# Two attention stages: rows of maxima issued inside a step, and projections on fp32 operands

## The edit

Two things. `max_rows` moves on TensorE from the hook after a step to the place after its first part (first attention, two parts) or second part (second attention, four parts); on ScalarE the copy of these rows moves ahead of the second half of the exponentials, and in the second attention the copy `out` of the values accumulator is issued one position later. And `xT`, `aT` and `aw` are single fp32 tiles, so each projection is one fp32 matmul in place of three fp16 ones, VectorE's remainders of `xT` and `aT` go, and the next user of TB waits for ScalarE's copy alone. The remainders of q and k stay. Left out of the diff: removed declarations.

```diff
@@ -88,7 +88,7 @@
         kzw = W0[:].bitcast(F16)[:, 0:KR * HG * T].rearrange("p (r j t) -> p r j t", r=KR, j=HG)
         kzf = w0[:].bitcast(F16).rearrange("p (r j t) -> p r j t", r=KR, j=HG)
         kpat = sb("kpat", [P, HG], F16)
-        aw = sb("aw", [P, 2, 2, 4, D], F16)
+        aw = sb("aw", [P, 2, 4, D])
         brow = sb("brow", [2, 2, 4 * D], F16)
         ones2 = sb("ones2", [2, T], F16)
         wr = sb("wr", [P, 2, E])
@@ -121,7 +121,7 @@
         rs = sb("rs", [P, 2, 2, NT])
         xz = sb("xz", [P, 2, NT])
         xn = sb("xn", [P, NT, D])
-        xT = sb("xT", [P, 2, 2, T], F16)
+        xT = sb("xT", [P, 2, T])
         rst6 = sb("rst6", [P, 2, NT, 6])
         rmv = sb("rmv", [P, 2, NT, 2])
         rve = sb("rve", [P, 2, NT])
@@ -160,7 +160,7 @@
         mxs = sb("mxs", [P, 2, NT, NH])
         rec = sb("rec", [P, NT, HG])
         ao = sb("ao", [P, NT, NH, DH])
-        aT = sb("aT", [P, 2, T], F16)
+        aT = sb("aT", [P, T])
         arena = sb("arena", [P, ARENA])
 
         def view(at, n, dt=F32):
@@ -716,16 +713,16 @@
 
                 def project(n, k, s_done, s_lo):
                     take(s_lo, nth(a, n))
-                    pe.wait_ge(s_xl, nth(a, n))
-                    product(PS[:, TB], lambda i: aw[:, a, i, k], lambda j: xT[:, n % 2, j], last=False)
+                    pe.wait_ge(s_xh, nth(a, n))
+                    mm(PS[:, TB], aw[:, a, k], xT[:, n % 2], start=True, stop=False)
                     bias(PS[:, TB], k, T).then_inc(s_done, 1)
 
                 def values_in(n):
                     take(s_v, nth(a, n))
-                    pe.wait_ge(s_xl, nth(a, n))
+                    pe.wait_ge(s_xh, nth(a, n))
                     for b in range(NT):
                         o = PS[:, TB, b * D:(b + 1) * D]
-                        product(o, lambda i: xT[:, n % 2, i, b * P:(b + 1) * P], lambda j: aw[:, a, j, 2], last=False)
+                        mm(o, xT[:, n % 2, b * P:(b + 1) * P], aw[:, a, 2], start=True, stop=False)
                         ins = mm(o, ones2[:, 0:P], brow[:, a, 2 * D:3 * D], start=False, stop=True)
                     ins.then_inc(s_vp, 1)
 
@@ -737,12 +734,8 @@
                     ins.then_inc(s_ot, 1)
 
                 def hook(t, p):
-                    if p in (0, 4, 8) and valid(t):
-                        max_rows(t, 1 + p // HG)
-                    if p == 12 and valid(t + 1):
-                        max_rows(t + 1, 0)
                     if p == 4 and valid(t + 2):
-                        take(s_xl, nth(a, t + 2))
+                        take(s_xh, nth(a, t + 2))
                         pe.wait_ge(s_pxn, nth(a, t + 2))
                         for k in range(NT):
                             ins = turn(PS[:, TB], xn[:, k], P, ident[:], k * P)
@@ -752,7 +745,7 @@
                     if p == 3 and valid(t - 1):
                         turn_out(t - 1, NG - 1)
                     if p == 5 and valid(t - 1):
-                        take(s_al, nth(a, t - 1))
+                        take(s_ah, nth(a, t - 1))
                         pe.wait_ge(s_ao, group(a, t - 1, NG - 1))
                         for k in range(NT):
                             ins = turn(PS[:, TB], flat(ao[:, k]), P, ident[:], k * P)
@@ -761,10 +754,10 @@
                         turn_out(t, (p - 6) // HG)
                     if p == 7 and valid(t - 1):
                         take(s_res, nth(a, t - 1))
-                        pe.wait_ge(s_al, nth(a, t - 1))
+                        pe.wait_ge(s_ah, nth(a, t - 1))
                         for k in range(NT):
                             o = PS[:, TB, k * D:(k + 1) * D]
-                            product(o, lambda i: aT[:, i, k * P:(k + 1) * P], lambda j: aw[:, a, j, 3], last=False)
+                            mm(o, aT[:, k * P:(k + 1) * P], aw[:, a, 3], start=True, stop=False)
                             ins = mm(o, ones2[:, 0:P], brow[:, a, 3 * D:4 * D], start=False, stop=True)
                         ins.then_inc(s_op, 1)
                     if p == 8 and valid(t + 2):
@@ -792,6 +785,11 @@
                                 maxima(*ahead(t, p), part)
                             if valid(t) and (full or part == 0 or p % HG == HG - 1):
                                 scores(t, p, part)
+                            if part == (1 if full else 0):
+                                if p in (0, 4, 8) and valid(t):
+                                    max_rows(t, 1 + p // HG)
+                                if p == 12 and valid(t + 1):
+                                    max_rows(t + 1, 0)
                         if p == 0 and full and valid(t - 1):
                             values(t - 1, POS - 1)
                         if p < 2 and not full and valid(t - 1):
@@ -931,20 +929,22 @@
                          PS[:, TB].rearrange("p (b c) -> p b c", c=DH), 1 / WS).then_inc(s_v, 1)
 
                 def hook(t, p):
-                    if full and p % HG == HG - 1 and valid(t):
-                        out(t, p // HG)
+                    if full and p and p % HG == 0 and valid(t):
+                        out(t, p // HG - 1)
+                    if full and p == 0 and valid(t - 1):
+                        out(t - 1, NG - 1)
                     if not full and p == 1 and valid(t - 1):
                         out(t - 1, NG - 1)
                     if not full and p in (5, 9, 13) and valid(t):
                         out(t, (p - 5) // HG)
                     if p == 4 and valid(t + 2):
                         eng.wait_ge(s_xt, nth(a, t + 2))
-                        copy(xT[:, t % 2, 0], PS[:, TB]).then_inc(s_xh, 1)
+                        copy(xT[:, t % 2], PS[:, TB]).then_inc(s_xh, 1)
                     if p == 2 and valid(t + 1):
                         values_in(t + 1)
                     if p == 5 and valid(t - 1):
                         eng.wait_ge(s_at, nth(a, t - 1))
-                        copy(aT[:, 0], PS[:, TB]).then_inc(s_ah, 1)
+                        copy(aT[:], PS[:, TB]).then_inc(s_ah, 1)
                     if p == 8 and valid(t + 2):
                         eng.wait_ge(s_q, nth(a, t + 2))
                         if nth(a, t + 2) > 1:
@@ -968,13 +968,13 @@
                             for part in range(HG // 2 if full else 1):
                                 probs(t, p, part)
                         hook(t if p else t - 1, (p - 1) % POS)
-                        if valid(t):
-                            for part in range(HG // 2 if full else 1, HG if full else 2):
-                                probs(t, p, part)
                         if p in (0, 4, 8) and valid(t):
                             max_rows(t, 1 + p // HG)
                         if p == 12 and valid(t + 1):
                             max_rows(t + 1, 0)
+                        if valid(t):
+                            for part in range(HG // 2 if full else 1, HG if full else 2):
+                                probs(t, p, part)
 
             routers(0)
             ffn(0)
@@ -1247,13 +1247,9 @@
 
             def attention_weights():
                 v.wait_ge(s_sp, 2)
-                hi, lo = aw[:, 0, 0].rearrange("p k d -> p (k d)"), aw[:, 0, 1].rearrange("p k d -> p (k d)")
-                link(vec.tensor_scalar(hi, PS[:, TB], WS, None, ALU.mult))
-                vec.scalar_tensor_tensor(lo, PS[:, TB], WS, hi, ALU.mult, ALU.subtract)
-                vec.tensor_scalar(wt32[:, 0:3], wst[:, 1, 0:3], lnwc[:], WS, ALU.mult, ALU.mult)
-                link(vec.tensor_scalar(wt32[:, 3], wst[:, 1, 3], WS, None, ALU.mult))
-                link(vec.tensor_copy(aw[:, 1, 0], wt32[:]))
-                vec.tensor_tensor(aw[:, 1, 1], wt32[:], aw[:, 1, 0], ALU.subtract)
+                vec.tensor_scalar(aw[:, 0].rearrange("p k d -> p (k d)"), PS[:, TB], WS, None, ALU.mult)
+                vec.tensor_scalar(aw[:, 1, 0:3], wst[:, 1, 0:3], lnwc[:], WS, ALU.mult, ALU.mult)
+                vec.tensor_scalar(aw[:, 1, 3], wst[:, 1, 3], WS, None, ALU.mult)
                 b = brow32[:, 1, 0:3 * D]
                 link(vec.tensor_tensor(b, b, PS[0:1, PVB, 0:3 * D], ALU.add))
                 link(vec.tensor_scalar(brow[0:1], brow32[:], WS, None, ALU.mult))
@@ -1382,17 +1378,10 @@
                     ins.then_inc(s_pxn, 1)
 
                 def hook(t, p):
-                    if p == 4 and valid(t + 2):
-                        v.wait_ge(s_xh, nth(a, t + 2))
-                        vec.tensor_tensor(xT[:, t % 2, 1], PS[:, TB], xT[:, t % 2, 0], ALU.subtract)\
-                           .then_inc(s_xl, 1)
                     if p == 3 and valid(t - 1):
                         normed(t - 1, NG - 1)
                     if p == 4 and valid(t - 2):
                         router_flip(fr, t - 2)
-                    if p == 5 and valid(t - 1):
-                        v.wait_ge(s_ah, nth(a, t - 1))
-                        vec.tensor_tensor(aT[:, 1], PS[:, TB], aT[:, 0], ALU.subtract).then_inc(s_al, 1)
```

(3 more changed lines are left out.)

## What the kernel has to compute

```
x = x + 0.5 * L0_ffn(layernorm(x))     # mixture of 8 experts, top 2, hidden 256
x = x + L0_attn(layernorm(x))          # 16 heads of 8, causal window of 32, no norm weights
x = x + 0.5 * L0_ffn(layernorm(x))
x = x + 0.5 * L1_ffn(layernorm(x))     # 8 experts, top 2, hidden 512
x = x + L1_attn(layernorm(x))          # below
x = x + 0.5 * L1_ffn(layernorm(x))

def L1_attn(z):                        # 16 heads of 8, full attention over 512 tokens
    zn = (z - mean) / sqrt(var + 1e-5) * ln_w + ln_b
    q, k, v = split(zn @ W_qkv + b_qkv)
    attn = softmax(q @ k.T / sqrt(8))
    return z + (attn @ v) @ W_proj + b_proj
```

## Baseline

| what | value |
|---|---|
| time, median of 3 runs | 3753.55 us (3753.36 to 3756.94) |
| profiled execution: its own time, its span | 3748.01 us, 3746.3 us |
| busy share of the span: TensorE, VectorE, ScalarE, GpSimd | 75%, 53%, 39%, 33% |
| the chain that ended last: TensorE, VectorE, ScalarE | 60%, 16%, 7% |
| first attention, from about 527 to 1385 us | 858 us, 16 sequences |
| second attention, from about 2226 to 3374 us | 1148 us, 16 sequences |
| second attention, 2350 to 2450 us: TensorE, VectorE, ScalarE busy | 87.70, 79.76, 57.76 us |
| granted TensorE clock in that stretch | 0.98 of full |
| VectorE, remainder of `xT`, 128x512 (line 1387) | 0.69 us each |
| ScalarE, copy of 128x512 out of PSUM (line 818) | 0.60 us each |

### Profiler output for the unedited kernel

How to read it: one execution, slowest core, us unless ns; L and a number is a source line. 1 busy time by engine, 2 the same in 40 slices (tenths; PEclk the granted TensorE clock), 3 DMA queues, 4 the chain that set the end, 5 groups by cost and what they waited for, 6 DMA issues and landing times.

```text
span 3746.3 us, 70910 instructions
## 1 busy us (share of the span) xinstructions
PE 2814.4 (75%) x23454; PEld 1707.0 (46%) x23454; DVE 2000.1 (53%) x5769; ACT 1456.3 (39%) x3050; POOL 1244.2 (33%) x1327
## 2 busy tenths in 40 slices
PE   2229968788888877962249969888888888995992
PEld 1227735555555545751138843323323333334882
DVE  3543345555555543336632237787778778762224
ACT  0114423333333323420125425555555655662451
POOL 4656620121211124655545541122122121113552
PEclk9999979899999888985569978999999999997996
DMA  6112221111121104222222221011111110002225
GB/s 140 39 57 87 85 81 49 53 50 51 52 57 38 42 21 126 86 78 67 67 61 74 73 79 35 28 46 38 31 46 37 30 42 27 29 11 60 74 74 154
DMA packets 264271, 222.62 MB, mean 59 GB/s; under 512 B 66278, under 2 KB 244460, under 8 KB 263404
## 3 DMA queue, kind: packets, MB, share of 16 engines
q1 hardware_dynamic: 229372, 146.98, 14.6%
q0 software_dynamic: 34560, 71.11, 5.5%
HBM read 114.00 MB, written 107.53 MB: 59 GB/s over the span
## 4 chain that ended last, share of the span: by engine, by line
PE 60%; DVE 16%; ACT 7%; issue 5%; POOL 5%; DMA 5%; SPq 2%; ACTq 0%; POOLq 0%; DVEq 0%
PE PS L496 15%; PE PS L587 11%; PE PS L500 5%; PE PS L624 5%; PE PS L676 5%; PE PS L645 4%; POOL slot_inputs L1058 4%; ACT arena L912 3%; DMA slot_inputs<-xs,slots 3%; DVE mxs L1343 3%; PE PS L713 3%; DVE xr L1139 3%; PE PS L628 2%; PE PS L695 2%; PE PS L632 2%
## 5 line engine op out<-in xcount | busy, mean ns | idle before, releaser
L912 ACT ACTIVATE arena<-PS 128x512 f32<-128x512 f32 (+1 forms) x1344 | 724.3, 584 | 820.7 <-PE PS L653 448.1
L1343 DVE TENSOR_REDUCE mxs<-PS 128x1 f32<-128x512 f32 x1024 | 642.5, 682 | 201.1 <-PE PS L624 198.2
L1065 POOL DMA_INDIRECT choice_outputs<-arena x568 | 545.5, 960 | 477.1 <-DVE arena L1315 238.0
L1058 POOL DMA_INDIRECT slot_inputs<-xs,slots x512 | 506.8, 990 | 490.7 <-DVE slots L1211 352.9
L624 PE MATMUL PS<-w,q 96*128 96x512 f16 x1024 | 405.8, 398 | 58.9 <-DVE mxs L1343 57.2
L645 PE MATMUL PS<-q,w 100*128 100x512 f16 x1024 | 395.8, 388 | 8.4 <-ACT arena L912 8.0
L1346 DVE TENSOR_REDUCE mxs<-PS 128x2 f32<-128x320 f32 x512 | 243.6, 488 | 289.3 <-PE PS L632 286.3
L818 ACT ACTIVATE arena<-PS 128x256 f16<-128x256 f32 (+2 forms) x586 | 260.4, 444 | 285.8 <-PE PS L500 184.5
L500 PE MATMUL PS<-ident,arena 128*128 128x128 f32 x1084 | 207.5, 295 | 192.7 <-DMA arena<-slot_inputs 94.8
L1070 POOL TENSOR_TENSOR rrs<-rve,mhalf 128x4 f32<-128x4 f32 x64 | 66.5, 1039 | 834.8 <-DVE rve L1153 834.3
L1300 DVE TENSOR_TENSOR arena<-PS,arena 128x256 f16<-128x256 f32 x284 | 120.5, 424 | 400.7 <-ACT arena L818 391.9
(11 more groups left out here) (178 smaller groups left out, 4237.4 us busy)
## 6 DMA issues: line engine op xcount, KB each, us to landing
arena<-slot_inputs SPq DMA_DIRECT2D x284, 129.0 KB, 2.2
G<-choice_outputs SPq DMA_DIRECT2D x128, 256.0 KB, 3.4
qk_parts<-qk SPq DMA_DIRECT2D x64, 256.0 KB, 2.2
q<-qk_parts SPq DMA_DIRECT2D x128, 96.0 KB
choice_outputs<-arena POOLq DMA_INDIRECT x568
slot_inputs<-xs,slots POOLq DMA_INDIRECT x512, 2.4
qk_parts<-qk SPq DMA_DIRECT2D x64, 128.0 KB, 2.4
W<-qk_parts SPq DMA_DIRECT2D x128, 48.0 KB
```

Source lines behind the costliest of these rows:

```text
L912: activate(pT[:, u % PTR, 0:n], PS[:, SC0 + u % NSC, 0:n], ACT.Exp, scale=SCALE).then_inc(s_pe, 1)
L1058: g.indirect_dma_start(Xs, bass.IndirectOffsetOnAxis(ap=slots[:, s, c, k:k + 1], axis=0), xs[:, n % XSR, k], None).then_inc(s_scat[c][n % ...
L1065: g.indirect_dma_start(Yt, bass.IndirectOffsetOnAxis(ap=xid[:, b % XRING, j, D:D + 1], axis=0), yb[:, b % YRING, j], None).then_inc(s_ysc[ ...
L1343: vec.tensor_reduce(mxs[:, m % 2, p % NT, col:col + 1], PS[:, MX0 + u % NMX], AX, ALU.max)\
```

## Timing with the edit

New time over old: 1.0219, so slower.

The kernel is slower: 3834.09 us (median of 9 runs, 3828.98 to 3867.5) against 3754.47 us for the kernel before (10 runs), ratio 1.0219 with a 95% interval of 1.0197 to 1.0241. That is 80 us.

A forecast was written before the change was run, and what follows sets the result against it. Both attentions were taken as bound by TensorE and its hand-offs through one PSUM bank, TB. Costs of 80 us less 40 us of gains gave +40 us, halved to 3774 us, range 3690 to 3815 us.

The forecast's parts named there:

- 80 us of costs: Both attentions: waits ahead of the moved rows, 26 and 22 us, and for the late accumulator copy, 32 us.
- 40 us of gains: First attention: two shorter hand-offs, 24 us; second attention: less VectorE work, 16 us.
- the late copy of the accumulator: Second attention: the values product waits for ScalarE's later copy, 0.5 us four times per sequence, 32 us.
- the shorter hand-offs: First attention, xT and aT: only ScalarE's copy is waited for, about 0.75 us less each, 24 us over 16 sequences.
- the main cause: Rows of maxima mid-step: TensorE waits there for TB's earlier user; 26 us first attention, 22 us second.
- the halving: The net +40 us was halved because part of the waits would hide behind VectorE, giving 3774 us.
- the old wait behind them: Second attention: the 1.44 us stall after the rows goes, a like one comes ahead; steps about 0.35 us longer, 22 us.
- the place of the rows: Mid-step rows: about 1 us at position 12 and 0.6 at 0, first attention, 26 us; second attention 22 us.
- Matmul time is about even: Projections: 512 columns need one fp32 product for three fp16 ones, so no cost or gain was counted.
- less VectorE work: Second attention: the values product fills the hand-off time anyway; this may give 1 us per sequence, 16 us.

## Afterwards

### Why the prediction failed on the size

The forecast was slower, 3774 us in a range up to 3815; measured were 3834. It added 80 us of costs and 40 us of gains, put the dearer fp32 matmuls at nothing, and halved the rest to +20 us. Tried one by one, the rows' move with the late copy of the accumulator cost 89 us, the shorter hand-offs gave 52, and the fp32 matmuls cost 71; the whole change costs 80. The direction and the mechanism of the main cause were right. The step that failed outright is the price of the fp32 matmuls, and the halving hid the rest.

**The main cause, forecast and shown.** The forecast said that rows of maxima in the middle of a step make TensorE wait there for the earlier user of TB, and that this costs more than the old wait behind them. With the rows' move alone (fp16 projections kept) the kernel took 3844.05 us, +89 us, and TensorE's idle time ahead of the rows grew by 91 us, from 22 to 113 us, in the traces. With the same move but the rows of positions 0 and 12 put one position later, where nothing is left to wait for, it took 3767.20 us. So 77 of the 89 us are the stalls at these two places and what follows from them (one of them, 1.2 us at position 12 of the second attention, the kernel before had too); the order of instructions by itself costs little (12 us are left, with the gain of the late accumulator copy and the two other waits in them).

**That 80 us of costs stand beside a measured 89 is in part luck.** The forecast put the place of the rows at 48 us and the late copy of the accumulator at 32. Alone, the late copy made the kernel 14 us faster, so if the two add, the place of the rows costs about 103 us.

**Position 12: the wait was about right, what follows it was not in the sum.** Forecast: about 1 us opens at position 12 of the first attention and 0.6 at position 0. In the change the wait ahead of the rows grew from 0.16 to 1.35 us at position 12 and from nothing to 0.69 at position 0 in most sequences, but the steps are 2.8 and 2.0 us longer. The last maxima that the rows need, which arrive behind 2.31 us of other VectorE work and which the forecast did not see, are 0.2 us of the 1.35. After the stall the granted clock fell (1.00 in the 3 us ahead, 0.73 in the next 3), so that the rows took 1.87 us in place of 1.04 and the matmuls behind them were slow as well: in 14 of 16 sequences at position 12 the rows took more than 1.3 us, where before it was 1 of 16. Over 700 to 1200 us the granted clock is no lower than before (0.91 and 0.90); in the kernel before the low stretches lie elsewhere. The Trainium skill, "TensorE: Matmul & The Clock Gate", section "What's actually happening", says that the clock is gated by how busy the array has been; the trace fits that here, with TensorE busy for 1.65 of the 3 us in which the clock fell and for all of the 3 in which it came back.

**"Matmul time is about even" was wrong.** This is the step that failed outright. One fp32 product was taken to replace three fp16 ones at equal price. The starts in the trace show 1.06 against 0.75 us at 512 columns and 0.42 against 0.27 at 128, 1.8 us per sequence and stage, about 58 us in all. Two runs that differ in this alone among what TensorE does (fp32 products, and three fp16 products with no wait for a remainder) took 3774.48 and 3703.71 us: 71 us. By their traces 50 us of it are in the second attention and 17 in the first, where the longer products come to 29 us each. The granted clock of the second was 0.94 with fp32 and 0.97 without (2450 to 3200 us); what ties the two together was not tried.

**The hand-offs were the right gain in the right place, and too small.** Forecast: 0.75 us at each of two hand-offs of the first attention, 24 us, and 16 us more in the second from less VectorE work. With the hand-offs shortened alone the kernel took 3703.71 us, -52 us. By the traces about 40 of it are in the first attention, where the two waits fall by 0.58 and 0.72 us (from 0.58 to nothing and from 2.11 to 1.39), close to the forecast, 21 us over 16 sequences, and the clock holds better (0.96 in place of 0.90 over 700 to 1200 us), which the forecast did not have; in the second it is about 6, where TensorE, busy 87.7 of 100 us before, and not VectorE sets the pace.

**The late copy of the accumulator was booked as a loss and is a gain.** Forecast: 0.5 us, four times per sequence, 32 us. The wait is there (0.35 to 0.56 us, 22 us in all), but alone the late copy made the kernel 14 us faster, 3740.62 us: ScalarE is no longer held by the values product, which had cost it 87.7 us in 64 waits, and the stall behind the rows at position 4 falls from 1.44 to 0.68 us. The forecast counted the wait that opens and not the one that closes.

**Halving the sum was wrong.** The forecast added +40 us and halved it because part of the waits would hide behind VectorE. They don't: with the rows' move alone the loss, 89 us with the late copy's gain already in it, is about as large as the growth of the waits ahead of the rows, 91 us, and in the change VectorE itself waits for TensorE's next scores during a mid-step stall (its idle time ahead of the maxima that ended with those scores rose from 485 to 688 us, by the two groups of the pages before and after).

**What stays open.** The two halves, the fp32 operands with their shorter hand-offs and the rows' move, give +19.5 and +89.1 us alone and +79.6 together. In the traces they do add up: 3748.01 us before, 3772.95 and 3839.44 with one half each, and 3868.93 with both, 121 us against 25 + 91. Most executions of the change, at 3829 to 3838 us, are shorter than that profiled one; their granted clock was 0.903 to 0.905, against 0.901 in the profiled one and in one more of 3867.5 us, and what else is shorter in them no trace shows. Why the clock falls behind some stalls and not behind others is open too.

### What to carry to other kernels

Where several jobs share one PSUM bank and one in-order engine, a job moved earlier moves its wait too: ask at the new place who used the bank last, when that is read out, when the job's own inputs are there, and what work that used to run ahead now stands behind. If the answer is a wait, one position later may cost much less: with two of the four rows one position on, the move cost 12 us in place of 89. Count such a wait in one queue: a view that takes the matmul and the weight-load queue together shows the same stall twice. Replacing a split by one product at the wider type should be priced by matmul durations from a trace at the same number of columns, and the shorter hand-off priced apart from it: here the two were worth +71 and -52 us.

### What the runs showed of the hardware

A 128x128 by 128x512 fp32 product took 1.06 us at the full clock, as two records, where three fp16 products took 0.75. At 128 columns it took 0.42 us, while an fp32 transpose of the same size took about 0.12 (in the second attention of the kernel before, the next matmul starts 0.49 us after a group of four), so a transpose is no measure of an fp32 product.

A stall of 1.35 us of TensorE at position 12 of the first attention was followed by a stretch at half clock (eight records in 1.87 us in place of 1.04). In the second attention of the same trace, stalls of 1.22 us at position 4 were followed by the same records in 1.04 us in every sequence; stalls of 1.32 us at position 8 by 1.04 us in one sequence and, in most cases, 1.87 in the next, by turns. And in the kernel before the rows at position 0 of the first attention took more than 1.3 us in 7 of 16 sequences with no wait ahead of them. So a stall of little over a microsecond cost its own length in some places and nearly twice that in others, and its length alone does not tell which.
